# Other numbers of filling matmuls in the first routing, and one fewer ahead of the first softmax maxima

## The diff under test

In the first feed-forward stage three counts of fills change: ahead of the wait for the chosen experts (FILL_RANK) 5 becomes 6, ahead of the row table (FILL_TABLE) 5 becomes 7, and between the row table and the weight table (FILL_WEIGHTS) 2 becomes 3. In the softmax stage the fills ahead of the first transposed maxima (FILL_MAX) go from 3 to 2. Nothing else is touched.

```diff
-    FILL_RANK, FILL_TABLE, FILL_GROUP, FILL_WEIGHTS, FILL_X, FILL_SECOND, FILL_LOOP = (5, 5, 1, 2, 3, 2, 3) if T == TILES else (3, 5, 1, 2, 6, 1, 1)
+    FILL_RANK, FILL_TABLE, FILL_GROUP, FILL_WEIGHTS, FILL_X, FILL_SECOND, FILL_LOOP = (6, 7, 1, 3, 3, 2, 3) if T == TILES else (3, 5, 1, 2, 6, 1, 1)
...
-        FILL_MAX = 3
+        FILL_MAX = 2
```

## The computation

```python
x = x + attn_a(layernorm(x))     # linear attention, 8 heads
x = x + ffn(layernorm(x))        # top 2 of 8 experts, hidden size 352
x = x + attn_b(layernorm(x))     # softmax attention, 16 heads
x = x + ffn(layernorm(x))        # the same experts

def ffn(x):
    scores = xt @ Wg.T
    topk_scores, topk_idx = top_k(scores, 2)
    gate, up = silu(xt @ W1[e].T), xt @ W2[e].T
    y = (gate * up) @ W3[e].T
    out = sum over the two chosen experts of topk_score * y
```

## Baseline

| what | value |
|---|---|
| time, median of 3 runs | 320.93 us (320.28 to 321.93) |
| profiled execution: its own time | 318.6 us |
| its span, slowest core (core 1) | 316.8 us |
| spans of cores 0 to 7 | 314.0, 316.8, 313.1, 316.3, 315.7, 311.1, 314.8, 310.3 us |
| mean granted TensorE clock, cores 0 to 7 | 0.989, 0.984, 0.989, 0.994, 0.983, 0.999, 0.984, 1.000 |
| PE busy on core 1 | 299.1 us (94%) |
| DVE busy, ACT busy on core 1 | 211.4 us (67%), 184.0 us (58%) |
| granted clock, core 1: 36 to 48 us, 48 to 60 us | 0.74, 0.83 |
| granted clock, core 7: 36 to 48 us, 48 to 60 us | 1.00, 1.00 |
| granted clock, core 3: 8 to 16 us, 36 to 60 us | 0.79, 1.00 |

### Its profile

One profiled execution on the slowest core, in us unless ns is written; L12 is line 12 of the kernel. 1 busy time (PEld: TensorE's weight loads), 2 busy tenths in 40 slices (PEclk: granted clock), 3 DMA queues, 4 the chain that ended last, 5 costly groups with the idle time before them and its releaser, 6 DMA issues. The chain is left out here.

```text
span 316.8 us, 6158 instructions; the slowest of 8 cores (310.3 to 316.8 us)
## 1 busy us (share of the span) xinstructions
PE 299.1 (94%) x2042; PEld 230.9 (73%) x2042; DVE 211.4 (67%) x589; ACT 184.0 (58%) x370; POOL 55.4 (18%) x73
## 2 busy tenths in 40 slices
PE   8999799899999999988999999999999998899994
PEld 3766588899999977546666666676766566689993
DVE  3658975458676657598979787988881158245763
ACT  2147971666554525588477768676668731366651
POOL 0400033443321001036000103000000001544100
PEclk9999967999999999999999999999999999999999
DMA  7992001101000000003000300110000010111000
GB/s 191 305 326 91 1 8 35 33 28 33 19 25 20 2 0 0 0 2 69 0 2 2 66 2 0 37 33 2 3 0 2 1 35 0 41 35 34 19 2 33
DMA packets 4125, 12.17 MB, mean 38 GB/s; under 512 B 1056, under 2 KB 1696, under 8 KB 3840
## 3 DMA queue, kind: packets, MB, share of 16 engines
q1 hardware_dynamic: 2880, 9.30, 10.1%
q0 software_dynamic: 1216, 2.49, 2.8%
HBM read 9.16 MB, written 1.05 MB: 32 GB/s over the span
## 5 line engine op out<-in xcount | busy, mean ns | idle before, releaser
L1236 DVE TENSOR_REDUCE s_row_max<-s_bank 128x1 f32<-128x512 f32 x128 | 80.6, 684 | 14.4 <-PE s_bank L1366 14.3
L1175 ACT ACTIVATE s_prob<-s_bank 128x512 f32<-128x512 f32 x128 | 69.0, 608 | 30.9 <-PE s_bank L1396 30.2
L1396 PEld LDWEIGHTS s_bank<-s_q_st,k_pad 128*128 128x128 f32 x256 | 43.0, 189 | 17.3 <-ACT s_prob L1175 9.3
L1396 PE MATMUL s_bank<-s_q_st,k_pad 128*128 128x256 f32 x256 | 55.3, 305 | 0.2 <-ACT s_prob L1175 0.2
L1366 PE MATMUL s_bank<-k_pad,s_q_st 128*128 128x512 f32 x128 | 52.4, 422 | 1.9 <-DVE s_row_max L1236 1.5
L620 POOL DMA_INDIRECT f_x_slot<-x_rows,f_x_index x38 | 36.4, 959 | 86.0 <-DVE f_x_index L753 41.2
L878 PE MATMUL f_bank<-w_high,f_x_parts 128*128 x152 | 38.7, 338 | 0.0
L1409 PE MATMUL s_bank<-s_prob,v_all 128*32 128x256 f32 x512 | 34.3, 385 | 0.4 <-ACT s_prob L1175 0.4
L152 PE MATMUL f_bank<-pack_first 128*128 128x256 f32 x120 | 34.0, 420 | 0.4 <-issue 0.4
L905 PE MATMUL f_bank<-w_out,f_turned 128*128 x228 | 32.3, 278 | 1.8 <-DVE both L800 1.7
L658 ACT ACTIVATE f_turned<-f_bank 128x512 f32<-128x512 f32 (+2 forms) x44 | 23.7, 538 | 16.4 <-PE f_bank L894 16.0
(11 more groups left out here) (172 smaller groups left out, 399.2 us busy)
## 6 DMA issues: line engine op xcount, KB each, us to landing
w_in<-in_w_in SPq DMA_DIRECT2D x2, 1408.0 KB, 13.2
w_out<-in_w_out SPq DMA_DIRECT2D x2, 768.0 KB, 17.7
k_pad<-s_k_st SPq DMA_DIRECT2D x12, 128.0 KB, 2.4
pack_b<-in_pack_b SPq DMA_DIRECT2D x1, 777.0 KB, 19.6
f_x_slot<-x_rows,f_x_index POOLq DMA_INDIRECT x38
x<-in_x SPq DMA_DIRECT2D x2, 256.0 KB, 3.8
x_rows<-both SPq DMA_DIRECT2D x2, 256.0 KB, 2.0
pack_first<-in_pack_first SPq DMA_DIRECT2D x1, 320.0 KB, 3.2
```

The costliest lines, as they stand in the source:

```text
L1175: nc.scalar.activation(prob[n % (2 * GH)][:].rearrange("p a q -> p (a q)"), e_bank(n)[:], ACT.Exp, scale=SCALE).then_inc(exp_done, 1)
L1236: nc.vector.reduce_max(row_max[u % 2][:, t, h, half:half + 1], p_s[n % RING][:], AX_X).then_inc(max_done, 1)
L1396: last = nc.tensor.matmul(e_bank(n)[:, a * UQ:(a + 1) * UQ], k_pad[g % 2][h][:, first:first + P], q_st[g][:, at:at + UQ], start=True, stop ...
```

## Timing with the edit

Change in run time: -1.4%.

| | before | after |
|---|---|---|
| median of four runs each, us | 320.61 (319.28 to 321.93) | 316.07 (315.8 to 316.57) |
| ratio, 95% interval | | 0.986 (0.9817 to 0.9904) |
| the profiled execution's own time, us | 318.6 | 316.57 |
| its span, slowest core, us | 316.8 (core 1) | 314.8 (core 4) |
| DVE, ACT busy on it, us | 211.4, 184.0 | 211.2, 184.5 |

The kernel became 4.5 us (1.4%) faster by the medians; 1.7 us were forecast. All comparisons leave out runs in which one die was over 1% longer than the other at a lower clock, or that lay over 1.5% above the fastest of their kernel, and call the others undisturbed; two kernels and the first set of a third so keep two runs each and no interval, and three runs of the kernel before (320.71, 321.28 and 322.92 us) are out although their worst cores, at 0.973 to 0.979, read like those of the runs kept.

The account below looks back on a forecast made before the run. TensorE was taken to wait for VectorE's routing chain at full clock, so the counts summed to 0 there; fewer low clocks gave 1.7 us, half of 3.5. Forecast 319.2 us, range 316.3 to 322.6.

Parts of the forecast that it names:

- the fills fit in the waits and cost nothing at full clock: First routing: added fills of 0.48, 0.96 and 0.48 us just fit gaps of 0.97, 1.04 and 0.52 us; sum 0.
- the softmax fill is worth nothing: Softmax, ahead of the maxima: TensorE still waits 0.21 us after three fills, so removing one only lengthens that wait.
- filling the waits keeps the clock high: First routing: 1.92 us of work in the gaps should keep some of the five low cores at the high level.
- some of them: Of the five of eight cores with a low clock in the routing, some were to stay at the high level.
- half of 3.5 us: Rank matmul to first transposed gather: a low clock costs 3.5 us; 1.7 us of it was estimated to reach the time.
- core 3, at 316.3 us without a low clock in the routing, would limit the gain: Whole kernel: core 3 ended at 316.3 us against core 1's 316.8, so only part of the 3.5 us arrives.
- The way to the other side: Clock falls all the same, or in the softmax gap of 0.69 us: about 322.8 us; slower given 0.19.
- its two prices: At the low clock, the fill ahead of the weight table costs 0.96 us, the two ahead of the table up to 1.9.

## Afterwards

### Why the prediction was wrong

The cause of the 4.5 us: before, TensorE waited 0.97, 1.04 and 0.52 us for VectorE in the first routing, and in this routing the granted clock of five of eight cores fell from 2.4 to 1.2 GHz; with one, two and one more filling matmuls in the waits it stayed up on all eight (one profiled execution each). From the rank matmul to the first gathered tile the worst cores before took 15.30 and 15.80 us, and all eight take 11.76 or 11.77 us after. In the runs of the changed kernel no core of 32 had a mean clock of 0.990 or less; in nine runs of the kernel before, in another set, 36 of 72 had. The Trainium skill, page "TensorE: Matmul & The Clock Gate", section "What's actually happening", lists two states of the array's clock, 1.2 and 2.4 GHz. The trace of the slowest core before agrees, where in windows of 2 us the clock reads 1.00 up to 40 us and 0.50 from 42 to 52 us.

- **That the fills fit in the waits and cost nothing at full clock: right.** One fill is 0.48 us in the forecast and took 0.42 to 0.43 us off a wait; the distances between the routing's own matmuls stayed within 0.01 us.
- **That the softmax fill is worth nothing: borne out by all that could be measured of it alone.** Its wait grew from 0.21 to 0.65 us and the next step kept its distance (1.36 and 1.37 us). With this fill alone taken out the kernel took 1.0006 of the time before (0.9949 to 1.0064). The routing's counts alone gave 0.9925 (0.9884 to 0.9967).
- **That filling the waits keeps the clock high: right, and more complete than "some of them".** Five cores of eight were low in the profiled routing before, none after. Each gap needed its own fill: with only the row table's two fills added the fall at about 41 us was gone from all eight cores and four still fell late in the routing; with only the other two added three cores fell at about 41 us and none late. Over all traces, falls that begin at 40 to 43 us were seen on 7 of 24 cores with five fills ahead of the row table and on 0 of 32 with seven; falls that begin at 44 to 50 us on 15 of 32 cores with the old counts ahead of ranks and weights and on 0 of 32 with the new ones. A short fall ahead of the rank matmul remained on 3 of those 32. With two fills fewer ahead of the row table, 68 of 72 cores were low and the kernel took 1.0065 of the time.
- **The failed step: the gain on the slowest core, taken as half of 3.5 us, 1.7 us; it measured 4.5 us.** The half came from one execution, in which core 3, with no low clock in the routing, ended at 316.3 us, 0.5 us ahead of core 1. But that core had had another low stretch at 8 to 16 us (0.79), and the execution was a mild one: its own time was 318.6 us, and the median of the runs was 320.61. Between the two profiled executions the time did fall by only 2.0 us, from 318.6 to 316.57. The timed runs show what the trace didn't: in 14 of 24 undisturbed runs of the kernel before the slowest core had a mean clock of 0.973 to 0.979, where core 1 of the profiled one read 0.984. The time is that of the slowest of eight cores, each with such losses or without, and the medians of the two kernels compare a usual maximum, not that one. The size varies with the set of runs too: the routing's counts alone gave 2.4 us by the ratio (nine runs beside 15), and the kernel before took 318.52 us there. The 4.5 us rest on four runs of each kernel, 3.1 to 5.9 us by the interval. The difference of 2.0 us between the profiled time and the median stood in the table before the forecast, and I had not used it.
- **That core 3, at 316.3 us without a low clock in the routing, would limit the gain: true of that execution, but not a limit on the median.** Core 3 had two things against it: the low stretch at 8 to 16 us, and later stages that take longer on some cores than on others. After the change the first expert loop, up to the first maxima, took 92.2 to 92.4 us on cores 4 to 7 and 91.3 to 91.5 on the others, and from there to the end it was 170.9 us on core 5 and 171.0 on core 7 and at most 170.0 on the rest; before, three cores had the longer loop, cores 1 and 3 among them. With the routing's counts alone changed, core 3 had the early low stretch in both profiled executions and no low clock in the routing, and ended at 316.2 and 315.5 us. With the whole change the early stretch fell on core 4, which ended at 314.8 us, and core 7, with the longest later stages and no early stretch, at 314.6. In none of the four runs did cores 5 and 7 read under 0.999. That is the draw of four runs, not something that the fills did, and it may be a part of why 316.07 us lies 1.0 us below the 317.05 of the routing's counts alone; no run here shows how large a part.
- **The way to the other side: its price is real, its condition didn't come about.** Where the clock fell all the same, with the fills ahead of ranks and weights alone, the worst core took 16.48 us from the rank matmul to the first gather instead of 15.80, and six fill records ahead of the weight table took 2.91 us, 0.97 us a fill. The removed softmax fill brought no fall: the clock read 1.00 from 140 to 150 us. The 322.8 us forecast for this way lie 1.9 us above 320.93, while its two prices add up to as much as 2.9 us.

What stays open: the fills ahead of the ranks and of the weights were never changed one without the other, so what each does by itself isn't shown, and the kernels with one part of the routing's counts have two undisturbed runs each, so their place between before and after rests on the clocks more than on the times (317.98 and 318.66 us; 317.84 and 320.5 us). Whether the softmax fill gives a few tenths of a per cent once the routing is filled isn't settled by the times: 0.986 for the whole change and 0.9925 for the routing's counts alone were measured in different sets.

### What to carry to other kernels

Where a stage alternates between TensorE and another engine, read the granted clock core by core and in windows of 2 to 4 us; a wait of half a microsecond that costs nothing on the path can still be followed by microseconds at half rate, and a filling matmul that fits in the wait is free while the clock is high and costs about twice its time once it has fallen (0.97 us here instead of 0.43). Put the fills in each of the waits, as the clock still falls at the one that is left open. For the time of a kernel on eight cores look at the slowest core of many runs, and compare the profiled execution with the median first: if it is well below, its slowest core isn't the usual one.

### What was not expected of the hardware

A busy TensorE stayed low: on a core of the kernel with one more fill ahead of the ranks and one more ahead of the weight table, where the clock fell at about 41 us, the engine was busy for 4.00 of 4.00 us in both windows from 44 to 52 us, and the granted clock was 0.50 in both. Once fallen, short matmuls with a weight load each, and a few fills between them, didn't bring the clock back for 10 to 13 us (from 42 to 52 us on the slowest core before, from about 41 to about 54 us on this one).

A fall has two prices here, by its place. One at the row table, about 41 us, lengthened the stretch from the rank matmul to the first gather by 2.9 to 5.3 us over all traces (14.61 to 17.07 against 11.76); one at 44 to 50 us, around the weight table and behind it, by 0.4 to 1.6 us up to the first gather (12.15 to 13.35), and the clock was back by about 54 us. A third kind began ahead of the rank matmul, at 32 to 36 us; where it was the only one, the stretch was even shorter (11.45 to 11.47 us), as the rank matmul itself came late.
